# Beta's projection in PSUM bank 7 instead of bank 0, in an eight-core decoder layer

### What does this kernel compute?

```python
q = silu(_dconv(x @ Wq, cqw, cqb))          # 4-tap convolution along the tokens
k = silu(_dconv(x @ Wk, ckw, ckb)) * DK ** (-0.5)
v = silu(_dconv(x @ Wv, cvw, cvb))
a = sigmoid(x @ Wa + ba)
beta = sigmoid(x @ Wb + bb)                 # one number for each token and head
def step(S, ins):                           # scanned over 512 tokens
    qt, kt, vt, at, bt = ins
    err = einsum('bhvk,bhk->bhv', S, kt) - vt
    Sn = at[..., None] * S - bt[..., None, None] * err[..., None] * kt[:, :, None, :]
    return Sn, einsum('bhvk,bhk->bhv', Sn, qt)
```

### What does the change do?

Beta is projected into bank 7, its sigmoid reads from bank 7, and TensorE's wait for that sigmoid ahead of the 24 projections is gone. The wait for the scaled beta ahead of the first spread into bank 7 stays.

```diff
-            nc.scalar.activation(betaT[:, :, :], PS[0:H, 0:B, :], ACT.Sigmoid, bias=bb_sb[:, 0:1]).then_inc(beta_sigmoid_ready, 1)
+            nc.scalar.activation(betaT[:, :, :], PS[0:H, 7:7 + B, :], ACT.Sigmoid, bias=bb_sb[:, 0:1]).then_inc(beta_sigmoid_ready, 1)
...
-                    ins = nc.tensor.matmul(PS[0:H, b, :], wb_sb[:, k, :], xT[:, k, b * L:(b + 1) * L],
+                    ins = nc.tensor.matmul(PS[0:H, 7 + b, :], wb_sb[:, k, :], xT[:, k, b * L:(b + 1) * L],
                                            start=(k == 0), stop=(k == KT - 1))
             ins.then_inc(beta_projected, 1)
...
-            pe.wait_ge(beta_sigmoid_ready, 1)
             for u in range(3 * H):
```

### Where does the old version spend its time?

How to read it: one execution, slowest core, us unless ns; L and a number is a source line. 1 busy time by engine, 2 the same in 40 slices (tenths; PEclk the granted TensorE clock), 3 DMA queues, 4 the chain that set the end, 5 groups by cost and what they waited for, 6 DMA issues and landing times.

```text
span 729.3 us, 11934 instructions; the slowest of 8 cores (712.2 to 729.3 us)
## 1 busy us (share of the span) xinstructions
PE 602.2 (83%) x3688; PEld 404.6 (55%) x3688; DVE 485.3 (67%) x1377; ACT 322.9 (44%) x816; POOL 326.6 (45%) x883
## 2 busy tenths in 40 slices
PE   3999878878888888898888869786686897899997
PEld 0433367766777777687777743363453445463333
DVE  4698287898888889878888965447694155660111
ACT  1666623555535555554555415325525651712111
POOL 5022176788877778787777730050070702000000
PEclk9999988999999999999999969998689999888888
DMA  3112400000000000000000007052000002630600
GB/s 90 51 58 64 146 1 1 2 1 1 2 1 1 1 2 1 1 1 3 1 1 2 1 0 202 1 195 73 1 1 11 2 1 84 241 131 25 235 1 9
DMA packets 12639, 30.03 MB, mean 41 GB/s; under 512 B 2544, under 2 KB 9328, under 8 KB 10272
## 3 DMA queue, kind: packets, MB, share of 16 engines
q1 hardware_dynamic: 12576, 29.26, 12.5%
HBM read 29.13 MB, written 0.13 MB: 40 GB/s over the span
## 4 chain that ended last, share of the span: by engine, by line
PE 43%; DVE 23%; POOL 15%; ACT 11%; issue 7%; DMA 0%; POOLq 0%; DVEq 0%; ACTq 0%; SPq 0%
PE PS L1559 5%; PE PS L1171 5%; DVE scratch L1666 4%; PE PS L1181 4%; PE PS L1142 3%; PE PS L1447 3%; DVE scratch L1918 3%; DVE PS L1694 2%; PE PS L1538 2%; PE PS L1272 2%; PE PS L1066 2%; POOL scratch L462 2%; PE PS L1492 2%; POOL scratch L618 2%; ACT scratch L790 2%
## 5 line engine op out<-in xcount | busy, mean ns | idle before, releaser
L1117 PE MATMUL PS<-scratch 128*128 128x128 f32 x512 | 74.5, 280 | 2.4 <-DVE scratch L1685 1.6
L1117 PEld LDWEIGHTS PS<-scratch 128*128 128x128 f32 x512 | 67.5, 196 | 4.7 <-issue 1.9
L1066 PE MATMUL PS<-xT,scratch 128*128 128x512 f32 x128 | 60.2, 617 | 4.1 <-ACT betaT L741 2.1
L1694 DVE TENSOR_TENSOR PS<-scratch,PS 128x96 f32<-128x96 f32 (+1 forms) x192 | 52.4, 273 | 11.8 <-POOL scratch L605 0.7
L1682 DVE TENSOR_TENSOR scratch<-PS,scratch 128x512 f32<-128x512 f32 x64 | 43.9, 686 | 24.1 <-issue 19.3
L1153 PE MATMUL PS<-ident,scratch 128*128 128x128 f32 x126 | 27.5, 301 | 37.6 <-DVE scratch L1746 36.9
L1666 DVE SCALAR_TENSOR_TENSOR scratch<-PS,cw,scratch 128x511 f32<-128x511 f32 (+2 forms) x72 | 48.4, 740 | 13.7 <-ACT scratch L761 13.3
L798 ACT ACTIVATE scratch<-PS 128x256 f32<-128x256 f32 x63 | 24.4, 387 | 57.4 <-PE PS L1153 57.0
L1142 PE MATMUL PS<-scratch 128*128 128x72 f32 x252 | 41.8, 289 | 9.7 <-ACT scratch L798 4.2
L1142 PEld LDWEIGHTS PS<-scratch 128*128 128x128 f32 x252 | 34.5, 198 | 19.6 <-issue 19.6
L1066 PEld LDWEIGHTS PS<-xT,scratch 128*128 128x128 f32 x128 | 23.9, 194 | 38.3 <-issue 29.5
(11 more groups left out here) (281 smaller groups left out, 1570.5 us busy)
## 6 DMA issues: line engine op xcount, KB each, us to landing
scratch<-w_gate_up SPq DMA_DIRECT2D x10, 1024.0 KB, 9.2
scratch<-w_qkva SPq DMA_DIRECT2D x32, 128.0 KB, 2.1
kept<-w_gate_up SPq DMA_DIRECT2D x4, 1024.0 KB, 6.4
scratch<-w_down SPq DMA_DIRECT2D x10, 128.0 KB, 8.8
kept<-w_o SPq DMA_DIRECT2D x1, 1024.0 KB, 9.8
kept<-slots SPq DMA_DIRECT2D x1, 1024.0 KB, 5.1
KQ<-w_gate_up SPq DMA_DIRECT2D x1, 1024.0 KB, 5.6
VO<-w_gate_up SPq DMA_DIRECT2D x1, 1024.0 KB, 5.0
```

Source lines behind the costliest of these rows:

```text
L1066: ins = nc.tensor.matmul(PS[:, bank, :], wh[:, u % RING, k, :], xT[:, k, :], start=(k == 0), stop=(k == KT - 1))
L1117: ins = nc.tensor.matmul(PS[:, DOT_FIRST[m % 2], :].rearrange("p (a t s) -> p a t s", t=C, s=HALF)[:, :, :, s], pick[:, s, :], own_block[: ...
L1694: return nc.vector.tensor_tensor(out=out, in0=from_half[:, :, t0 - s0:t1 - s0], in1=err.unsqueeze(2).to_broadcast([P, NP, t1 - t0, HALF]), ...
```

### What were the times without the change?

| what | value |
|---|---|
| time, median of 3 runs | 725.14 us (724.53 to 725.95) |
| profiled execution, its own time | 731.08 us |
| its span, core 1, the slowest | 729.3 us |
| spans of the 8 cores | 712.2 to 729.3 us |
| granted TensorE clock, mean of core 1 / core 4 | 0.919 / 0.952 |
| busy share of the span: TensorE, VectorE, ScalarE, GpSimd | 83%, 67%, 44%, 45% |
| chain that ended last, whole span | PE 43%, DVE 23%, POOL 15%, ACT 11%, issue 7% |
| chain, 0 to 90 us, by line | DVE L1666 34.1%, PE L1066 18.0%, ACT L761 10.2%, issue 10.2% |

### What was expected?

Early on, one thread sets the pace: TensorE's beta projection, ScalarE's sigmoid, then the projections and convolutions. From 725.1 us, 2.1 us for the earlier start and 0.3 us for the clock gave 722.7 us, range 720.3 to 725.2 us.

### Faster or slower?

The edit hardly moved the run time (-0.4%).

The changed kernel takes 722.39 us (median of 12 executions) against 725.15 us for the one before (median of 12): 2.76 us less. The ratio is 0.996, with a 95% interval from 0.9943 to 0.9976, that is 1.7 to 4.1 us less. The profiled execution took 720.51 us; the one of before had taken 731.08 us. That pair differs by far more than the medians, so the traces are read for where the time moves, and the size is taken from the medians.

The account below looks back on a forecast made before the run.

Parts of the forecast that it names:

- the start of the projections: Early kernel: without the wait for beta's sigmoid, the first key projection starts at about 16.25 us, 2.1 us earlier.
- the lead passes to the end: From the convolution onward: all phases behind it depend on its results, so 2.1 us carries through, 725.1 to 723.0 us.
- the chain of waits: The convolution leads it from about 19.0 us to about 76 us; it should move 2.1 us forward.
- The first convolution: First projection ready at about 19.0 us, 2.75 us after its start, just as ScalarE comes free from sigmoid and scaling.
- The clock term: First three projections: if the idle gap causes the clock dip, up to 1.7 us more on dipping cores; 0.3 us counted.
- the prediction's other side: Clock dips move, recurrence or last phases run longer at half clock, eating the 2.1 us: about 726.5 us; slower 0.08.

### Why the prediction of 722.7 us was right, and which term was mis-sized

The prediction took the start of the projections 2.1 us forward, carried that to the end, added 0.3 us for the clock and gave 722.7 us. 722.39 us were measured, 2.76 us less than before.

**The main cause is the removed wait, which lets the projections start 2.1 us sooner.** Before, TensorE ended beta's projection at 16.2 us and stood idle for 2.11 us until ScalarE had taken the sigmoid out of the bank that the next product needed; now the projections start at 16.2 us. With the wait put back and beta left in bank 7, the idle time and the start at 18.4 us were those of before, and cores with a mean granted clock of 0.944 or more took 714.1 us against 713.9 us, so it is the wait and not the bank.

**That the lead passes to the end** was argued from the chain of waits, and holds where the clock was equal. On a core that was granted the same clock in the recurrence before and after, the lead was 1.4 us at the end of the convolutions (75.6 to 74.2 us) and 2.0 us at the recurrence's last output (435.7 to 433.7 us), at the first GELU of the experts and in the span (712.2 to 710.2 us). The same slope shows in the other direction: projections delayed by 6.85 us with TensorE idle gave spans 6.8 us longer, and by 1.7 us, 1.8 us longer, on cores with a clock of 0.944 or more. On the slowest core of the profile after the lead was lost on the way: granted 0.78 to 0.92 from 26 to 130 us, where before it had 1.00 from 26 to 92 us and 0.82 from 92 to 130 us, it gave the recurrence's last output 2.3 us later than before. So the runs do not show how the 2.76 us of the slowest core are made up.

**The first convolution: the step holds, but for another reason on some cores.** The prediction had the first projection ready at about 19.0 us, just as ScalarE came free. On core 1 it came earlier: ScalarE went from the scaling straight to the first convolution at 18.90 us and waited for nothing. On six of the eight cores (18.60 to 18.90 us) ScalarE's table load, sigmoid and scaling now set that moment. So at the first convolution the gain is 1.5 to 1.7 us on the three cores whose projections already ran at full clock (20.4 to 18.9 or 18.7 us), 2.2 us on core 1, and 3.2 and 3.6 us on the two slowest (22.2 to 19.0 and to 18.6 us); by the end of the convolutions it was 1.9 us on core 0 (75.6 to 73.7 us), which was granted 1.00 from 28 to 34 us in both profiles.

**The clock term was mis-sized.** The prediction counted 0.3 us, since "not every core shows it". In the profile before five of eight cores did: the first three projections took 5.42 us on three cores, 7.11 us on three, and 8.22 and 8.27 us on two. With the gap filled by two unused products and the start left late they took 5.31 to 5.42 us on all 16 cores of two executions, so the idle gap is the cause; the kernel then ended 1.1 us sooner on cores granted 0.944 or more and 2.1 us sooner on cores granted 0.90 to 0.93. With the change itself they took 5.42 to 6.24 us, 1.0 us less than before in the mean of the eight cores. So the term was about 1 to 2 us, and not 0.3 us. The Trainium skill, page "TensorE: Matmul & The Clock Gate", section "What's actually happening", says that the engine's clock has a low and a full level, that activity releases the full one, and that the same kernel shows different numbers of slow products from run to run. The trace agrees, from core to core of one execution: the same 12 products took 5.42 to 8.27 us.

**What kept the sum right is in part luck:** the clock returned more than was counted, and part of the gain was given back, as the prediction's other side had it, though it was not in the sum. The start's 2.1 us and the 1.1 to 2.1 us of the filled gap make 3.2 to 4.2 us; the median shows 2.76 us. The prediction's other side had the granted clock's dips fall in the recurrence or the last phases, at half clock; here they came sooner, at 0.81. From 36 to 77 us, in the convolutions, 10 of 16 profiled cores of the changed kernel were granted less than 1.00, but only 2 of 64 in the eight profiles in which the projections started as before or later, both with TensorE's idle gap lengthened. In the profile after, cores 4 to 7 fell to 0.81 at about 28 us and ended the convolutions 0.0 to 3.0 us ahead of before, where cores 0 to 3 ended them 1.7 to 3.6 us ahead; in another execution six cores at 0.81 ended them later than any core of before. That the earlier start causes the fall was not shown apart from the differences between chips and executions. Nor is it settled how the gain splits: cores with a clock of 0.944 or more gain 3.5 to 4.6 us, more than 3.2 us, and some of those were granted more clock in the recurrence too (from 92 to 130 us one had 0.96 where the core of before had 0.87); cores at 0.90 to 0.93 gain 2.8 us, only 0.7 us more than with the gap filled and the start left late.

### What carries over to other kernels?

A buffer shared by two unrelated steps turns into a wait; if the second user is at the head of the longest chain, moving the first user to a bank that is needed only later is worth about the idle time in front of that head, here 2.1 us for no added instruction. The granted clock behind it has to be watched, which fell sooner on 10 of 16 cores here. The Trainium skill, page "PSUM — Partial Sum Buffer", section "PSUM bank collisions raise a hardware error", has engines kept apart by bank and quadrant rather than by address. By that rule the wait could not have been dropped with beta left in bank 0; no run here shows a collision, as the change moved the bank with the wait. When the gain is below the run-to-run spread of a profile, follow the lead from stage to stage on cores with equal granted clock: the two profiles' spans, 729.3 and 718.7 us, would have told of 10.6 us.

### What was not expected of the hardware?

An idle gap of only 2.11 us, between products, decided whether a core's next products ran at the full or the low level of the clock, and differently on cores running the same program: 5.42 to 8.27 us for the same three projections. Behind gaps of 3.8 and 9.0 us they were slowed on all eight cores (6.80 to 8.88 us); with the gap of 2.1 us or that of 9.0 us filled by unused products they were slowed on none (5.31 to 5.42 us). With the change, which leaves no gap, they took 5.42 to 6.24 us.

The granted clock in the rows doesn't show all of it. Before, core 5 took 8.22 us for those products with 1.00 in the row (stretch, length, PE busy, PEclk, DMA share, GB/s):

```profile
18.30:26.20 7.90, 7.82 (x12) 1.00 0.09 24
```

Core 1, with 0.50 in its row at 20 us, took 7.11 us. The same products at their steady 5.42 us show that both were slowed. Beta's four records, 0.88 us each (3.53 / 4) against 0.45 us (5.42 / 12) for products of the same width later, carry 1.00 as well.
